# Last stage of a quantised feed-forward kernel: sharing out the clip and the scaling of group 3

## The edit

Group 3 is now treated as the groups around it: ScalarE scales 1664 of its columns and GpSimd 384, and VectorE's scaling of it goes. GpSimd clips the 384 columns of each shared group (2 to 15) itself, two groups behind its scaling; VectorE clips the 1664 of ScalarE. TensorE waits for both clips.

```diff
-SCALED_BY_DVE = 3
 ACT_COLS = 1664
...
         def shared(c):
-            return 2 <= c < NG and c != SCALED_BY_DVE
+            return 2 <= c < NG
...
             def scale_h2(c):
-                wait(pool, h2q_ready, 2 * (c - RING2 + 1))
+                if RING2 <= c < RING2 + 2:
+                    pool.wait_ge(h2q_ready, 2 * (c - RING2 + 1))
                 pool.tensor_scalar(u2_sb[c % RING2][:, ACT_COLS:KB * GT], h2_cols(c, ACT_COLS, KB * GT), s_quant[:, 1:2], 0.0, ALU.mult, ALU.add).then_inc(u2_by_pool, 1)
+
+            def clip_h2(c):
+                pool.wait_ge(u2_by_pool, c - 1)
+                pool.wait_ge(y_full, 2 * (c - 1))
+                pool.tensor_scalar(h2q[c % 2][:, ACT_COLS:KB * GT], u2_sb[c % RING2][:, ACT_COLS:KB * GT], QMAX, QMIN, ALU.min, ALU.max).then_inc(h2q_by_pool, 1)
...
-            for c in range(NG):
-                if shared(c):
-                    scale_h2(c)
+            scale_h2(2)
+            scale_h2(3)
+            for c in range(2, NG):
+                clip_h2(c)
+                if c + 2 < NG:
+                    scale_h2(c + 2)
...
             def quantise(c):
-                wait_scaled(c)
+                last = ACT_COLS if shared(c) else KB * GT
+                dve.wait_ge(u2_by_act, c)
                 wait(dve, y_full, 2 * (c - 1))
                 if c < NG - 1:
-                    clip(c, 0, KB * GT).then_inc(h2q_ready, 2)
+                    clip(c, 0, last).then_inc(h2q_ready, 2)
                     return
                 clip(c, 0, HALF).then_inc(h2q_ready, 1)
-                dve.wait_ge(u2_by_act, NG - 1)
-                dve.wait_ge(u2_by_pool, NG - 3)
-                clip(c, HALF, KB * GT).then_inc(h2q_ready, 1)
+                dve.wait_ge(u2_by_act, NG)
+                clip(c, HALF, last).then_inc(h2q_ready, 1)
...
             quantise(1)
-            scale_h2(SCALED_BY_DVE, 0, KB * GT)
             add_residual(0)
...
             def phase_c(c, r):
                 pe.wait_ge(h2q_ready, 2 * (c + 1))
+                if not (isinstance(c, int) and c < 2):
+                    pe.wait_ge(h2q_by_pool, c - 1)
                 wait(pe, out_ready, c - 3)
...
                     pe.wait_ge(h2q_ready, 2 * NG - 1 + half)
+                    if half:
+                        pe.wait_ge(h2q_by_pool, NG - 2)
```

More of the change, by code:

```diff
@@ L268, in build @@
         z_gelu = sem("z_gelu")
-        first_half, h2q_ready, y_full, stored = (sem(n) for n in ("first_half", "h2q_ready", "y_full", "stored"))
+        h2q_ready, h2q_by_pool, y_full, stored = (sem(n) for n in ("h2q_ready", "h2q_by_pool", "y_full", "stored"))
         u2_by_act, u2_by_dve, u2_by_pool, out_ready = sem("u2_by_act"), sem("u2_by_dve"), sem("u2_by_pool"), sem("out_ready")
```

## What the kernel has to compute

```python
def _quant_act_int8(x):
    amax = jnp.maximum(jnp.quantile(jnp.abs(x), 1.0 - BOUNDARY_RANGE), EPS)
    s = QMAX / amax
    q = jnp.clip(jnp.round(x * s), QMIN, QMAX) / s
    return x + jax.lax.stop_gradient(q - x)
...
h = _layernorm(x, ln_g, ln_b)
h = _qlinear(h, w1)
h = jax.nn.gelu(h, approximate=False)
out = _qlinear(h, w2)          # _qlinear: einsum of the quantised x and ternary w
...
x = x + _L0_ffn_ref(_layernorm(x, axis=-1), ...)
```

## Where the time went without the edit

| | us |
|---|---|
| device time, median of 3 runs | 218.5 (218.21 to 219.0) |
| the profiled execution's own time | 219.38 |
| its span | 217.6 |
| VectorE busy over the span | 190.3 |
| ScalarE busy over the span | 151.2 |
| TensorE matmul busy over the span | 165.7 |
| GpSimd busy over the span | 86.4 |
| last stage, first scaling to end of span | 190.14 to 217.6 |

### Its profile

How to read it: one execution, slowest core, us unless ns; L and a number is a source line. 1 busy time by engine, 2 the same in 40 slices (tenths; PEclk the granted TensorE clock), 3 DMA queues, 4 the chain that set the end, 5 groups by cost and what they waited for, 6 DMA issues and landing times. The chain is left out here.

```text
span 217.6 us, 4638 instructions
## 1 busy us (share of the span) xinstructions
PE 165.7 (76%) x1261; PEld 125.8 (58%) x1261; DVE 190.3 (87%) x706; ACT 151.2 (69%) x265; POOL 86.4 (40%) x167
## 2 busy tenths in 40 slices
PE   8999999999999999745334497677656593367883
PEld 8889999999999999733233132222213131157663
DVE  1379999999999999997587799999999879699994
ACT  2878899999999999524300188888865260499991
POOL 4568968644444445222000125555544200064420
PEclk9999999999999999975555569999999678558999
DMA  4853232322222100000000000000000000005776
GB/s 134 254 153 86 80 82 77 80 77 79 77 77 78 32 25 3 0 2 0 0 0 2 0 0 2 3 0 0 0 2 0 3 0 2 2 0 165 210 205 194
DMA packets 20319, 11.88 MB, mean 55 GB/s; under 512 B 1165, under 2 KB 20046, under 8 KB 20302
## 3 DMA queue, kind: packets, MB, share of 16 engines
q1 hardware_dynamic: 20302, 11.68, 19.0%
HBM read 7.48 MB, written 4.19 MB: 54 GB/s over the span
## 5 line engine op out<-in xcount | busy, mean ns | idle before, releaser
L611 ACT ACTIVATE h<-ps,deq 128x512 f32<-128x512 f32 x64 | 40.2, 685 | 34.3 <-PE ps L1362 33.4
L985 DVE MAX8 top<-ps 128x8 f16<-128x172 f32 (+1 forms) x180 | 45.6, 323 | 2.2 <-PE ps L1354 2.0
L1354 PE MATMUL ps<-w12T,hq 128*128 128x512 bf16 x64 | 21.9, 427 | 13.5 <-DVE top L985 10.3
L663 DVE BATCH_NORM_STATS2 h<-x_sb 128x6 f32<-128x256 f32 (+1 forms) x64 | 24.2, 419 | 7.1 <-DMA x_sb<-in_x 5.6
L416 POOL TENSOR_TENSOR h<-h,minus_half 128x8 f32<-128x8 f32 (+1 forms) x20 | 27.8, 1392 | 1.9 <-POOL h L403 0.3
L588 ACT ACTIVATE h<-x_sb,h 128x127 f32<-128x127 f32 (+1 forms) x64 | 26.2, 482 | 0.1
L1385 PE MATMUL ps<-w12T,h2q 128*128 128x128 bf16 x256 | 18.9, 234 | 7.6 <-DVE h2q L1113 7.2
L1385 PEld LDWEIGHTS ps<-w12T,h2q 128*128 128x128 bf16 x256 | 16.2, 105 | 10.2 <-DVE h2q L1113 7.2
L1362 PE MATMUL ps<-hq,w12T 128*128 128x512 bf16 x64 | 21.1, 413 | 0.0
L1354 PEld LDWEIGHTS ps<-w12T,hq 128*128 128x128 bf16 x64 | 4.9, 105 | 26.7 <-DVE top L985 11.2
L705 DVE TENSOR_SCALAR h<-x_sb,h 128x128 f32<-128x128 f32 (+1 forms) x64 | 18.8, 355 | 1.3 <-POOL h L416 1.3
(11 more groups left out here) (216 smaller groups left out, 373.1 us busy)
## 6 DMA issues: line engine op xcount, KB each, us to landing
x_sb<-in_x SPq DMA_DIRECT2D x16, 256.0 KB, 3.0
out_x<-x_sb SPq DMA_DIRECT2D x15, 256.0 KB, 2.3
h<-in_ctx SPq DMA_DIRECT2D x16, 154.0 KB, 2.2
h<-in_w SPq DMA_DIRECT2D x2, 256.0 KB, 3.8
out_x<-x_sb SPq DMA_DIRECT2D x2, 128.0 KB, 2.3
h<-in_wq_bq SPq DMA_DIRECT2D x1, 64.5 KB, 2.5
h<-in_wk_bk SPq DMA_DIRECT2D x1, 64.5 KB, 2.6
h<-in_wv SPq DMA_DIRECT2D x1, 64.0 KB, 2.9
```

The lines of the kernel that those rows point to most:

```text
L611: act.activation(h2[:, n * GT:(n + 1) * GT], bank[4 + n % ZT_BANKS], ACT.Gelu, scale=deq[:, 0:1]).then_inc(gelu_out, 1)
L663: last = dve.bn_stats(stat[:, j:j + 2, :].rearrange("p j c -> p (j c)"), group(x_sb, g, j, 2).rearrange("p (j e) -> p e j", j=2))
L985: last = dve.max(dst[:, at:at + TOP], ps[:, 2 * k:2 * k + 2, n:HID:SEG2])
L1354: last = pe.matmul(bank[2 * k + j], hq[r][:, t:t + T], w1T[:, :], start=True, stop=True)
```

## A guess before measuring

The prediction took VectorE and ScalarE as both full in the last stage, with ScalarE's queue setting the end: 1.57 - 0.12 = 1.45 us on 218.5 gives 219.95, forecast as 220.0 us, between 219.3 and 220.9.

## Timing with the edit

New time over old: 1.0095, so slower.

The change made the kernel slower: 220.28 us against 218.38 us (medians of 11 runs each), a ratio of 1.0095 with a 95% interval of 1.0072 to 1.0118. (The ratio is estimated over all these runs; the quotient of the two medians is 1.0087.) The profiled execution has a span of 219.1 us.

What follows compares the result with a forecast made beforehand.

Steps and rivals of the forecast that it cites:

- ScalarE's queue is full and one piece more costs 1.57 us: Last stage: ScalarE has no idle time, so one added 1664-column piece moves its queue's end from 212.79 to about 214.36 us.
- forecast sum: Last stage's end: 1.57 us for ScalarE's piece minus 0.12 for the smaller last half clip, 1.45 us later.
- The tail behind ScalarE shrinks from 2.02 to 1.9 us: Clip and residuals after ScalarE's queue: as before, but the second half clip, 640 instead of 1024 columns, gives back some 0.1 us.
- GpSimd has room for a clip beside each scaling, even at the same price, so it should set no pace: Last stage: GpSimd, busy 5.88 of 16 us, takes on the added clips without setting the pace.
- The way to the other side: Last stage: if buffers freed by VectorE's clips set ScalarE's pace, some 3 us relief gives about 216.5 us; faster: 0.03.
- TensorE's clock might dip: Last stage: TensorE, busy about two thirds instead of 13.05 of 16 us, may lose granted clock, adding up to a microsecond.

## Looking back

### Why the prediction was right in the time and only half right in the reason

The main cause of the measured 1.0095: the last stage had two engines full at once, VectorE and ScalarE, and the change made both queues longer. ScalarE got one more piece of 1.57 us. VectorE lost work but got slower: GpSimd's new clip runs at the same time as VectorE's, which then takes 0.91 us instead of 0.58, so a group costs VectorE 1.49 us instead of 1.29. With ScalarE's piece of group 3 moved to VectorE and GpSimd's clip kept, the kernel took 1.0114 of the time before; with GpSimd's clip put back on VectorE and ScalarE's piece kept, 1.0059; with the piece moved to VectorE and GpSimd's clip cut to 16 columns together, 0.9988.

That the time, 220.28 us, came so close to the forecast 220.0 us is in part luck. The forecast counted ScalarE's limit alone, and the stage grew by 1.84 us, of which ScalarE's piece alone accounts for 1.35 to 1.47 us. The limit that in fact came last was one that the forecast priced at nothing; it stood only about half a microsecond behind ScalarE's.

- **ScalarE's queue is full and one piece more costs 1.57 us: right.** It ended 1.56 us later, counted from its start, and with GpSimd's clip put back on VectorE the stage ended 1.47 us later than before; with GpSimd's clip cut to 16 columns, where the last half clip is smaller as in the change, it ended 1.35 us later. The forecast sum was 1.45. The chain of waits before had named VectorE alone; the zero idle time in ScalarE's groups showed the second limit.
- **The tail behind ScalarE shrinks from 2.02 to 1.9 us: missed.** It grew to 2.30 us (214.10 to 216.40), since VectorE was behind when ScalarE finished. Where GpSimd clips nothing or 16 columns it was 1.92 and 1.80 us. The smaller last half clip did give 0.10 us (0.31 us for 640 columns, 0.41 for 1024) where 0.12 was counted.
- **"GpSimd has room for a clip beside each scaling, even at the same price, so it should set no pace": this is the step that failed.** GpSimd had the time by its busy share (5.88 of 16 us before, from 196 to 212 us), but a busy share says nothing of what its work does to another engine. Its busy time went to 14.12 of 16 us, because besides the added clips its scaling became longer (0.81 us from 0.59), and VectorE's clip took 0.33 us more. The rows of before hid it: there GpSimd waited for VectorE's clip before each scaling, which put the scaling beside the residual, where neither slowed the other (0.59 and 0.74 us).
- **The way to the other side, that VectorE's relief of some 3 us speeds ScalarE up through the ring buffers: neither half held.** The relief was not there: the 1.6 us of scaling group 3 filled time in which VectorE otherwise waits for the first products (1.4 us of waits after), and the shorter clips became longer ones. And where VectorE did get ahead and waited for ScalarE, with GpSimd's clip put back or cut to 16 columns, ScalarE's queue ended 24.22 us behind the start of the stage, as in the change (24.21): its pace was its own.
- **TensorE's clock might dip: it did not.** The granted clock was 1.00 from 199 us to the last products before and after, though from 199 to 212 us TensorE was busy 9.44 of 13 us instead of 10.68.

The Trainium skill, "SBUF — State Buffer", section "Who interferes with whom", states that a `tensor_scalar` of VectorE in a two-port mode and a GpSimd instruction exclude each other: whichever issues first holds the shared ports for the whole instruction, and the other waits. The trace agrees: GpSimd's clip began at 203.63 and ended at 204.14 us, VectorE's, begun 0.04 us later, ended 0.44 us behind that; then GpSimd's scaling, begun under VectorE's clip, became 0.22 us longer in its turn. A later start gives nearly the same distance: with GpSimd's clip cut to 16 columns a clip of VectorE began at 198.26 us, 0.26 us into GpSimd's scaling, which ended at 198.59, and the clip ended at 199.04, 0.45 us behind that. So in both cases the clip's end followed the end of GpSimd's instruction. Not all of the clip waited: alone it takes 0.58 us, some 0.14 us more than stood behind that end. In which mode the clip ran, no trace shows. The same section of the Trainium skill's page "SBUF — State Buffer" also states that a VectorE instruction with at most one SBUF input, outside those modes, does not contend; the residual, which reads PSUM and one SBUF tensor (and one factor per partition), took 0.73 to 0.75 us with and without GpSimd beside it.

One more point on reading. The chain that ended last names ScalarE for 10% of the span of the kernel after:

```profile
ACT 10%; DVE 8%; PE 6%; issue 1%; ACTq 1%; DVEq 0%
```

Yet with ScalarE's piece moved to VectorE nothing was gained. The chain turned to ScalarE at 212.35 us, where its signal for group 14 came last; but VectorE was then in a residual from 211.95 to 212.68 us and began the clip at 212.61, the same 0.66 us behind the residual's start as in the groups around it. That signal cost nothing, for VectorE was still busy when it came.

### What to carry to other kernels

Before moving work to an engine with time to spare, look at which instructions of the busy engine it will run beside, and how long each takes alone and together: a share of busy time does not show that two instructions exclude each other. A wait that looks superfluous, here GpSimd's wait for a clip, may be what keeps two such instructions apart; no run changed that wait alone, so this rests on the traces. And where two queues are full at once, look at both: undoing one cause alone can show little or no gain though it is a real cause.

### What had not been expected of the hardware

VectorE's clip of 1664 columns takes 0.58 us alone and 0.91 us when it begins 0.04 us behind GpSimd's clip of 384. GpSimd's scaling of 384 columns takes 0.59 us beside a residual, 0.81 us when it begins some 0.55 us into a clip, and 0.98 us when it begins 0.05 or 0.06 us into one. GpSimd's clip of 16 columns still takes 0.20 us outside a clip of VectorE, against 0.51 us for 384: its cost falls far less than the columns do.
